# A graph kernel's slot updates: sums moved into PSUM banks on TensorE, one scaling moved to ScalarE

### What does this kernel compute?

```python
def layer0(x, ew, src, dst):                      # 8 heads of 16
    hp = (x @ W_fc.T).reshape(n, 8, 16)
    score = einsum('ehf,f->eh', hp[src] + hp[dst], w_attn)
    e = leaky_relu(score + log1p(ew)[:, None])
    alpha = softmax of e over the edges of one dst
    return segment_sum(alpha[..., None] * hp[src], dst).reshape(n, 128) + bias

def layer1(x, src, dst):
    h = (x @ W_src).reshape(n, 8, 16)
    s = einsum('ehd,hd->eh', leaky_relu(h[src] + (x @ W_dst)[dst], 0.2), attn)
    alpha = softmax of s over the edges of one dst
    out = segment_sum(alpha[..., None] * h[src], dst) @ W_out + b_out + x
    return layernorm(out) * gamma + beta

x = layernorm(x + layer0(x, ew, src, dst))
x = layernorm(x + layer1(x, src, dst))
...                                               # two further layers
```

### What does the change do?

In the first layer's update, the bias (as a product of ones with three bf16 parts), the rows and the aggregate (as products with the identity) are added by PE in bank 0 or 1; DVE takes the statistics from the bank and ACT scales from the bank. In the second, the rows are added by PE in the bank of the W_out products, of which there are now two (2 and 5); DVE and ACT read the bank, and DVE's order becomes aggregate, statistics, gamma and beta. The bias is a sixth row of `b3`. The root is taken from the bank's statistics; mean times root is formed on DVE in `nmr`. The loads wait for the PE sums, and the first update's store has a lag of 3 turns.

```diff
...
@@ -685,49 +688,41 @@
                 def aggregate(g, b, r, first):
                     c = Chain(dve, s_agg[k])
                     c.start(g, AGG[k])
-                    hold(dve, s_cl[k][b], r * CLD[k] + CLD[k])
                     for i in range(ET):
                         hj = H[:, bass.ds(g * ET + i, 1), 0:D].rearrange("p a f -> p (a f)")
                         c.inc(v.scalar_tensor_tensor(hj, Cf[:, 0:D], firstm[:, bass.ds(g * ET + i, 1)], hj, ALU.mult, ALU.add))
                     c.sync()
-                    if not first and k == 1:
-                        hold(dve, s_wt, g - 1)
+                    if not first:
+                        hold(dve, (s_x0s, s_wt)[k], g - 1)
                     hg = H[:, bass.ds(g * ET, ET), 0:D]
                     to = quad(bufc, b)
                     c.inc(v.tensor_tensor(to.rearrange("p j (h f) -> p j h f", f=HD),
                                           hg.rearrange("p j (h f) -> p j h f", f=HD),
                                           B[:, :, bass.ds(g * ET, ET)].rearrange("p h j -> p j h").unsqueeze(3).broadcast_to([P, ET, HEADS, HD]),
                                           ALU.mult))
-                    if k == 0:
-                        c.sync()
-                        c.link(v.tensor_tensor(to, to, bufa[:, b, 0:ET, :], ALU.add))
-                        c.inc(v.tensor_tensor(to, to, bc(bias_bc[:], ET), ALU.add))
-                        stats(c, lambda i: bufc[:, b * ET + i, :], ET, 0, b)
                     c.finish()
 
-                def stored_before(g, b, r, first):
-                    if not first:
-                        hold(dve, s_cs[k][b], r * 16)
-
-                def out0(g, b, r, first):
-                    c = Chain(dve, s_xo[k])
-                    c.start(g, XO[0])
+                def stats0(g, b, r, first):
+                    c = Chain(dve, s_x0v)
+                    c.start(g, 2 * ET)
+                    hold(dve, s_x0s, g + 1)
+                    stats(c, lambda i: PS[b][:, i * D:(i + 1) * D], ET, 0, b)
+                    c.finish()
+
+                def root0(g, b, r, first):
+                    c = Chain(dve, s_x0r)
+                    c.start(g, 2)
                     hold(dve, s_rc[0], g + 1)
                     c.link(v.reciprocal(rs[:, 0, b, 0:ET], rs[:, 0, b, 0:ET]))
-                    stored_before(g, b, r, first)
-                    scale(c, lambda i: bufc[:, b * ET + i, :], lambda i: bufb[:, b, i, :], ET, 0, b)
+                    c.inc(v.scalar_tensor_tensor(nmr[:, b, 0:ET], mvs[:, 0, b, 0:ET, 0], -1.0, rs[:, 0, b, 0:ET],
+                                                 ALU.mult, ALU.mult))
                     c.finish()
-
 
                 def y1(g, b, r, first):
                     c = Chain(dve, s_y[1])
-                    c.start(g, 1 + 2 * ET)
+                    c.start(g, 2 * ET)
                     hold(dve, s_wm, g + 1)
-                    if not first:
-                        hold(dve, s_z, g * Z1 - Z1)
-                    c.inc(v.tensor_tensor(quad(bufd, b), PS[2][:, :].rearrange("p (j f) -> p j f", f=D),
-                                          bufa[:, b, 0:ET, :], ALU.add))
-                    stats(c, lambda i: bufd[:, b * ET + i, :], ET, 0, b)
+                    stats(c, lambda i: PS[2 + 3 * b][:, i * D:(i + 1) * D], ET, 0, b)
                     c.finish()
 
                 def z1(g, b, r, first):
...
@@ -743,8 +738,8 @@
                     c.finish()
 
 
-                skewed(dve, {0: [(aggregate, 0), (out0, 1)],
-                             1: [(y1, 1), (aggregate, 0), (z1, 2)]}[k])
+                skewed(dve, {0: [(aggregate, 0), (stats0, 1), (root0, 2)],
+                             1: [(aggregate, 0), (y1, 1), (z1, 2)]}[k])
                 dve.wait_ge(s_agg[k], EG * AGG[k])
                 dve.wait_ge(s_xo[k], EG * XO[k])
 
...
@@ -1145,9 +1140,10 @@
 
                 def y_scaled(g, b, r, first):
                     hold(act, s_rc[1], g * 4 + 4)
+                    if not first:
+                        hold(act, s_z, g * Z1 - Z1)
                     for i in range(ET):
-                        y = bufd[:, b * ET + i, :]
-                        last = a.activation(y, y, ACT.Identity, scale=rs[:, 0, b, i:i + 1], bias=nmr[:, b, i:i + 1])
+                        last = a.activation(bufd[:, b * ET + i, :], PS[2 + 3 * b][:, i * D:(i + 1) * D], ACT.Identity, scale=rs[:, 0, b, i:i + 1], bias=nmr[:, b, i:i + 1])
                     last.then_inc(s_ys, 1)
 
                 def out1(g, b, r, first):
...
@@ -1260,11 +1256,18 @@
             exps(0)
 
             def sqrt0(g, b, r, first):
-                hold(act, s_agg[0], g * AGG[0] + AGG[0])
+                hold(act, s_x0v, g * (2 * ET) + 2 * ET)
+                a.activation(rs[:, 0, b, 0:ET], mvs[:, 0, b, 0:ET, 1], ACT.Sqrt, bias=eps[:, 0:1]).then_inc(s_rc[0], 1)
+
+            def scale0(g, b, r, first):
+                hold(act, s_x0r, g * 2 + 2)
                 if not first:
-                    hold(act, s_xo[0], g * XO[0] - XO[0])
-                a.activation(rs[:, 0, b, 0:ET], mvs[:, 0, b, 0:ET, 1], ACT.Sqrt, bias=eps[:, 0:1]).then_inc(s_rc[0], 1)
-            groups(act, sqrt0)
+                    hold(act, s_cs[0][b], r * 16)
+                for i in range(ET):
+                    last = a.activation(bufb[:, b, i, :], PS[b][:, i * D:(i + 1) * D], ACT.Identity,
+                                        scale=rs[:, 0, b, i:i + 1], bias=nmr[:, b, i:i + 1])
+                last.then_inc(s_xo[0], 1)
+            skewed(act, [(sqrt0, 1), (scale0, 2)])
             for q in range(2):
                 hold(act, s_cs[0][q], (PAIRS + 1 - q) * 16)
             groups(act, project)
...
@@ -1422,6 +1425,15 @@
             mm(PS[1][:, 0:1], right[:], dd[:, 0:1]).then_inc(s_eset, 1)
             pe.wait_ge(s_vset, mark["setup"])
 
+            def sum0(g, b, r, first):
+                hold(pe, s_cl[0][b], r * CLD[0] + CLD[0])
+                hold(pe, s_agg[0], g * AGG[0] + AGG[0])
+                if not first:
+                    hold(pe, s_xo[0], g - 1)
+                mm(PS[b][:, :], ones3[:], b3[:, 5, 0:D].unsqueeze(1).broadcast_to([P, ET, D]), stop=False)
+                mm(PS[b][:, :], ident[:], bufa[:, b, 0:ET, :], start=False, stop=False)
+                mm(PS[b][:, :], ident[:], bufc[:, b * ET:(b + 1) * ET, :], start=False).then_inc(s_x0s, 1)
+
             def project(g, slot, r, first):
                 b = slot % 2
                 hold(pe, s_ga[1][slot], r * 64 + 64)
...
@@ -1481,11 +1493,14 @@
 
                 def times_wout(g, b, r, first):
                     hold(pe, s_we, g + 1)
-                    if not (isinstance(g, int) and g == 0):
-                        hold(pe, s_y[1], g * (1 + 2 * ET))
-                    mm(PS[2][:, :], ones3[:], b3[:, 3, 0:D].unsqueeze(1).broadcast_to([P, ET, D]), stop=False)
+                    hold(pe, s_cl[1][b], r * CLD[1] + CLD[1])
+                    if not first:
+                        hold(pe, s_ys, g - 1)
+                    bank = PS[2 + 3 * b]
+                    mm(bank[:, :], ones3[:], b3[:, 3, 0:D].unsqueeze(1).broadcast_to([P, ET, D]), stop=False)
+                    mm(bank[:, :], ident[:], bufa[:, b, 0:ET, :], start=False, stop=False)
                     for i in range(ET):
-                        o = PS[2][:, i * D:(i + 1) * D]
+                        o = bank[:, i * D:(i + 1) * D]
                         last = mm(o, bufT[:, 0, i, :], wout[:], start=False, stop=i == ET - 1)
                     last.then_inc(s_wm, 1)
 
...
@@ -2009,9 +2026,9 @@
                     if not first:
                         if k == 1:
                             hold(sp, s_xb, g - 1)
-                            hold(sp, s_y[1], (g - 1) * (1 + 2 * ET))
+                            hold(sp, s_wm, g - 1)
                         else:
-                            hold(sp, s_agg[k], (g - 1) * AGG[k])
+                            hold(sp, s_x0s, g - 1)
                     sp.dma_start(bufa[:, b, 0:ET, :], rows4([x0_dst, t1][k], g)).then_inc(s_slots_in[b], 16)
 
                 def store(g, b, r, first):
...
@@ -2021,7 +2038,7 @@
                 def store_rows(g, b, r, first):
                     hold(sp, s_cr[k], g * 4 + 4)
                     sp.dma_start(rows4(t2[k - 1], g), trow[:, b, 0:ET, :]).then_inc(s_rows_out[b], 16)
-                skewed(sp, {0: [(load_, 0), (store, 2)],
+                skewed(sp, {0: [(load_, 0), (store, 3)],
                             1: [(load_, 0), (store, 4), (store_rows, 7)]}[k])
 
             def parts_of(g):
...
```

More of the change, by code:

```diff
@@ L222, in build @@
         wext = sb("wext", [P, 3, EXT])
-        b3 = sb("b3", [P, 5, EXT], bf16)
+        b3 = sb("b3", [P, 6, EXT], bf16)
         w31a = sb("w31a", [P, 2 * D])
@@ L313, in build @@
         Hflat = H[:, :, :].rearrange("p j e -> p (j e)")
-        brow = Hflat[0:3, 15 * EXT:20 * EXT].rearrange("p (n e) -> p n e", e=EXT)
```

(18 more changed lines are left out.)

### What does the profiler show before the change?

The page is one execution under the profiler, slowest core; times in us unless marked ns, Lnnn a source line. Parts: engine busy times, 40 slices in busy tenths (PEclk is TensorE's granted clock), DMA queues, the critical chain, the costliest instruction groups (busy, mean ns, idle before and its releaser), DMA issues. The chain is left out here.

```text
span 4976.0 us, 66063 instructions
## 1 busy us (share of the span) xinstructions
PE 2489.9 (50%) x14393; PEld 2005.0 (40%) x14393; DVE 3259.0 (65%) x11863; ACT 2060.8 (41%) x5047; POOL 3507.5 (70%) x3621
## 2 busy tenths in 40 slices
PE   2888888888600016631666444451000038988900
PEld 1777777677500016631555343441000025555500
DVE  5888888888668865578666576775444445445444
ACT  2777777777500002321555443452222222223266
POOL 5888888888487776621555676776777777777754
PEclk9999999999855558875666666765555569999955
DMA  2455555555332222210222476564333334444466
GB/s 85 167 181 185 190 191 192 192 191 186 143 100 66 82 79 78 75 37 16 86 89 83 153 227 190 178 197 138 110 120 109 111 87 87 83 82 89 74 207 209
DMA packets 342922, 640.12 MB, mean 129 GB/s; under 512 B 62657, under 2 KB 173870, under 8 KB 342700
## 3 DMA queue, kind: packets, MB, share of 16 engines
q1 hardware_dynamic: 244384, 498.82, 29.4%
q0 software_dynamic: 91296, 113.23, 11.1%
q10 hardware_dynamic: 7020, 25.60, 1.3%
HBM read 292.56 MB, written 348.92 MB: 129 GB/s over the span
## 5 line engine op out<-in xcount | busy, mean ns | idle before, releaser
L1112 ACT ACTIVATE work<-ps 128x512 f32<-128x512 f32 (+4 forms) x968 | 485.1, 536 | 690.2 <-PE ps L1408 232.9
L1861 POOL DMA_INDIRECT work<-t,gsrc x588 | 625.3, 1063 | 181.2 <-issue 167.3
L1749 POOL DMA_INDIRECT work<-t,gsrc x392 | 404.0, 1031 | 172.4 <-issue 109.3
L1952 POOL DMA_INDIRECT acc<-work,idx_add x196 | 310.4, 1583 | 132.5 <-ACT work L1112 78.6
L1777 POOL TENSOR_TENSOR rs<-rs,half 128x8 f32<-128x8 f32 x196 | 365.8, 1866 | 16.3
L1408 PE MATMUL ps<-wext,H 128*128 128x130 f32 x2352 | 370.4, 299 | 0.0
L1408 PEld LDWEIGHTS ps<-wext,H 128*128 128x128 f32 x2352 | 359.4, 214 | 24.6 <-issue 17.9
L904 DVE TENSOR_TENSOR S<-work,S 128x7 f32<-128x7 f32 x84 | 14.0, 167 | 467.6 <-DMA work<-t,gsrc 467.6
L1637 PE MATMUL ps<-ident,colv 128*1 128x128 f32 x3 | 1.1, 373 | 614.4 <-DVE colv L996 614.4
L1896 POOL DMA_INDIRECT acc<-work,dscat x196 | 255.5, 1304 | 70.4 <-issue 70.4
L1284 ACT ACTIVATE work<-work,B 128x128 f32<-128x128 f32 x588 | 190.2, 391 | 266.7 <-DVE work L948 263.8
(11 more groups left out here) (336 smaller groups left out, 8704.2 us busy)
## 6 DMA issues: line engine op xcount, KB each, us to landing
t<-work SPq DMA_DIRECT2D x144, 520.0 KB
t<-H SPq DMA_DIRECT2D x96, 512.0 KB, 4.0
work<-t SPq DMA_DIRECT2D x84, 455.0 KB, 5.3
work<-t SPq DMA_DIRECT2D x147, 256.0 KB, 2.9
sums_now<-work SPq DMA_DIRECT2D x84, 448.0 KB, 2.8
t<-work SPq DMA_DIRECT2D x56, 455.0 KB, 3.2
H<-in_x SPq DMA_DIRECT2D x48, 512.0 KB
acc<-H SPq DMA_DIRECT2D x48, 512.0 KB, 5.0
```

The lines of the kernel that those rows point to most:

```text
L1112: a.activation(to, of, ACT.Copy).then_inc(sem_, 1)
L1749: q.indirect_dma_start(out=to, out_offset=None, in_=table, in_offset=bass.IndirectOffsetOnAxis(ap=rows_, axis=0)).then_inc(sem_, 16)
L1861: q.indirect_dma_start(out=got[:, n % 3, i, :], out_offset=None, in_=t2[k - 2][:, :], in_offset=bass.IndirectOffsetOnAxis(ap=gsrc[:, lo + ...
L1952: q.indirect_dma_start(out=acc[:, :], out_offset=bass.IndirectOffsetOnAxis(ap=idx_add[:, g % 2, i:i + 1], axis=0), in_=bufb[:, g % 2, i, : ...
```

### How fast was the old version?

| what | value |
|---|---|
| time, median of 3 runs | 4994.23 us (4981.73 to 5011.25) |
| profiled execution, its time and its span | 4977.78 us, 4976.0 us |
| busy share: POOL, DVE, PE, ACT | 70%, 65%, 50%, 41% |
| mean granted TensorE clock | 0.737 |
| first layer's update on DVE | about 1512 to 1826 us |
| second layer's update | about 2312 to 2762 us |
| slices 20 to 22 of 40 (124.4 us each): PE busy, granted clock, in tenths | 6 6 6, 6 6 6 |

### Faster or slower?

The edit saved 0.74% of the run time.

The changed kernel takes 4965.6 us against 4998.1 us, each the median of 11 runs: a ratio of 0.9926, 95% interval 0.9907 to 0.9944. Faster, by 0.7%, and well short of the 117 us forecast. The profiled executions stand at spans of 4976.0 and 4944.7 us.

A forecast was written before the change was run, and what follows sets the result against it. The prediction took POOL to bound the first layer's update and a loop of DVE, PE and ACT the second. Savings of 22 + 95 = 117 us off 4994 gave about 4877 us, range 4845 to 4925 us.

The forecast's parts named there:

- The three products on PE and the scaling on ACT fit into the slack: First layer's update: the three products per group moved to PE and ACT's scaling cost no time.
- strongest rival: Second update: PE at the lower clock level, period 9.7 us, 25 us more, ending near 5019 us; slower given 0.02.
- POOL bounds the first update, and its look-ups shorten by 22 us: First layer's update: POOL's look-ups set its end; with two of three 128x512 DVE instructions gone, POOL ends about 22 us sooner.
- The aggregate ahead of the statistics opens the loop of the second update: Second update: the new order opens the DVE, PE and ACT loop, removing DVE's wait of 1.9 us per group.
- The addition taken from DVE brings another 0.8 us per group: Second update: without the addition and its gap DVE needs 0.8 us less per group, about 6.5 us.
- A period near 7.0 us, and a higher clock: Second update: denser work raises PE's clock from about 0.6; period falls from 9.2 to near 7.0 us, saving about 95 us.

### Why was the prediction wrong?

- **The main cause of the outcome.** The change gains about 90 us in the second layer's update and loses 52 us by the end of the first layer's, where it makes a loop through two PSUM banks: a group's sum on PE waits for ACT's scaling of the group two before, whose root stands on DVE behind the statistics of the group between, which wait for PE's sum of that group. Sum 4.2, statistics and root 1.9, scaling 1.5 us follow each other in turns of about 7.8 us (7.5 on average), with PE at its lower clock level over most of the sums; before, DVE alone took about 6.3. The next gather on POOL then waits 80.4 us for the last rows and starts at 1888.8 us instead of 1836.8. With four banks, and the same instructions, it started at 1808.6 us and the kernel took 4867.4 us; with two banks and the root and scaling one turn earlier it took 4864.5 us. The changed kernel took 4965.6 us and the kernel before 4998.1; the forecast time for the change was 4877 us.
- **"The three products on PE and the scaling on ACT fit into the slack"**: this step failed, and it carried the miss: 52 us lost where 22 were to be gained. It put the moved work at nothing and gave no working for it. The time that POOL leaves is (1835 - 1512)/49 = 6.6 us per group. Each engine's busy time in the changed kernel does fit, PE's 188/49 = 3.8, DVE's 163/49 = 3.3 and ACT's 88/49 = 1.8 us; the order in which the engines wait for each other didn't: 7.8 us. Both the waits in the diff (the sum waits for the scaling of two groups before) and the lags (statistics 1, root 2) were there to be followed around once.
- **The clock has a part in that step.** In the loop the sum ran at the lower of the two clock levels (1.2 of 2.4 GHz): 4.0 us in most turns, at a granted clock of 0.50 to 0.52. With four banks it took 2.1 us at 1.00 in 37 of 49 turns. An estimate from these: at the higher level a turn would be 7.8 - (4.0 - 2.1) = 5.9 us, and over 48 turns the last sum would start near 1799 us instead of 1877.4, so that nearly all of the wait of 80.4 us would be gone. By this estimate the loop and the lower level lost the 52 us together; no run had the loop at the higher one. A slow sum without the loop cost little: with the root and scaling a turn earlier, sums of 3.4 us and more stood in turns of 4.5 us. The forecast did name the lower level as its strongest rival, but for the second update, where the clock rose.
- **"POOL bounds the first update, and its look-ups shorten by 22 us"**: right in mechanism and near in size, but worth nothing in the changed kernel. A look-up took 972 ns instead of 1116 on average, and the gather behind them could start 28 us earlier (1808.6 against 1836.8) as soon as the rows were there in time. DVE's additions and products of 128x512 are what stretches them: in the kernel before a look-up beside none of them took 0.97 us on average, beside one 1.27, beside two 1.35. The Trainium skill (SBUF — State Buffer, section "Who interferes with whom") says that a DVE instruction with two SBUF inputs contends with a GpSimd instruction that reads SBUF. The trace agrees (POOL is GpSimd, and the look-ups' indices `src_i` lie in SBUF): two of three such instructions per group are gone, and 0.144 us per look-up with them. Not each overlap stretches: beside the one that is left a look-up took 0.94 to 1.43 us.
- **"The aggregate ahead of the statistics opens the loop of the second update"**: right. The order alone, with the addition left on DVE and one bank, took the kernel to 4909.8 us from 4990.6, and DVE's wait for PE in that update from 92.1 to 11.0 us; the order with the second bank and the rows added by PE, the first update untouched, took it to 4909.6.
- **"The addition taken from DVE brings another 0.8 us per group"**: the size was off. 33.7 us of addition gave way to 27.0 us more of waiting for PE, which carries the added product (1.1 us per group; the forecast had 1.8, at the clock of before). In the traces 10 us are left of 40, and in the times nothing that can be measured.
- **"A period near 7.0 us, and a higher clock"**: borne out, in part by luck. From DVE's first aggregate to its last are 48 turns, (2696.6 - 2359.3)/48 = 7.0 us (before, (2745.4 - 2313.9)/48 = 9.0), and the clock of the stage went from 0.61 to 0.91. But the order alone gave 7.3 us and the addition only about 0.3 more; the half microsecond that the forecast kept above its 6.5 us for DVE made up for the 0.8.
- **The range, 4845 to 4925 us**: too narrow on the slow side. The one slow case that was worked out had PE at the lower clock level in the second update; none had the first update end later than before.

### What carries over to other kernels?

When work moves to other engines and several of them now share a buffer, follow one buffer around once: who frees it, what stands before the freeing in that engine's order, and what that waits for. A sum of busy times per engine shows none of this; a loop's length over the buffers in it does, and one lag in a list, or two more buffers, can be worth more than the work that was moved. The Trainium skill (Perfetto Trace Analysis, section "Matmuls") advises to rotate independent groups of matmuls through different PSUM banks, so that the evacuation of one overlaps the next group's matmuls. The runs agree, and show that two banks need not be enough: with the reader a turn late two gave 7.5 us per group on average and four some 4, and with the reader a turn earlier two gave 4.6.

### What did the runs show of the hardware?

In the loop the higher clock came mostly when PE had nothing to run: the granted clock was 0.53 on average over the 49 sums and 0.71 over the waits between them. Stretches of the changed kernel's first update: one sum, and the wait behind it (bounds; length; busy us of PE, of its weight loads, of DVE, ACT, POOL; granted clock; DMA share; GB/s):

```profile
1601.48:1605.48 4.00, 3.99 (x5) 1.29 (x5) 0.29 (x1) 0.00 (x0) 3.00 (x4) 0.51 0.19 66
1605.48:1609.24 3.76, 0.00 (x1) 0.03 (x2) 2.64 (x14) 1.80 (x5) 2.83 (x3) 0.94 0.28 70
```

The granted clock was 0.51 over the sum and 0.94 over PE's wait behind it, and the next sum, with 3.6 us, had 0.58. So the mean of 0.61 for the update flatters the sums in it: those of 4.0 us, most of the 49, had 0.50 to 0.52. The clock was high over a sum once, in the second turn (0.84, 2.5 us); PE then sat idle for 4.0 us, the following sum had 0.70, PE sat idle for 3.3 us at 0.50, and the next sum took 4.0 us at 0.50. With four banks PE sat idle 1.6 us in the median turn, and in 37 of 49 turns the two products in fp32 took 1.9 us at 1.00, against 3.6 us at 0.50 in the loop. That the wait is what kept the sum at the lower level is argued from this; no run changed the one and left the other.
